# A decoder layer on one core: another order of transfers, weight pieces and far lines in the first units of attention 1

**Profile.** How to read it: one execution, slowest core, us unless ns; L and a number is a source line. 1 busy time by engine, 2 the same in 40 slices (tenths; PEclk the granted TensorE clock), 3 DMA queues, 4 the chain that set the end, 5 groups by cost and what they waited for, 6 DMA issues and landing times.

```text
span 1168.6 us, 24701 instructions
## 1 busy us (share of the span) xinstructions
PE 1104.7 (95%) x8369; PEld 512.7 (44%) x8369; DVE 893.7 (76%) x2810; ACT 815.3 (70%) x1548; POOL 584.6 (50%) x596
## 2 busy tenths in 40 slices
PE   5699999999999999978999999999889999999998
PEld 2344444444444444434422223223223666666666
DVE  3578888888788878875998998998985668565654
ACT  4466767766666666764488897888887867657563
POOL 0988888888888888865334444442322140000000
PEclk9899999999999999998999999999999999999999
DMA  7645333343333333203222222121205324234200
GB/s 223 177 109 141 97 108 86 86 124 87 86 86 88 86 86 86 65 1 87 69 72 68 71 73 62 56 76 55 60 6 184 106 72 145 91 99 136 73 19 19
DMA packets 81570, 102.86 MB, mean 88 GB/s; under 512 B 11842, under 2 KB 73026, under 8 KB 81446
## 3 DMA queue, kind: packets, MB, share of 16 engines
q1 hardware_dynamic: 81286, 100.90, 29.6%
q10 hardware_dynamic: 160, 0.39, 0.2%
HBM read 65.27 MB, written 10.68 MB: 65 GB/s over the span
## 4 chain that ended last, share of the span: by engine, by line
PE 39%; DVE 6%; ACT 5%; issue 4%; ACTq 0%
PE a_s L1498 11%; PE a_m L1484 7%; PE a_o L1417 7%; PE a_m L1367 4%; DVE a_mx L1839 4%; PE a_a L169 3%; PE a_s L1397 3%; PE a_s L1484 2%; ACT a_pt L1642 2%; PE a_s L169 1%; PE a_a L1425 1%; ACT a_osb L1648 0%; DVE a_mx L1836 0%; DVE a_junk L1836 0%; ACT a_qk L1712 0%
## 5 line engine op out<-in xcount | busy, mean ns | idle before, releaser
L1642 ACT ACTIVATE a_pt<-a_s 128x512 f32<-128x512 f32 (+1 forms) x448 | 228.9, 574 | 47.6 <-PE a_s L1397 44.6
L705 ACT ACTIVATE a_pt<-a_s 128x512 f32<-128x512 f32 x256 | 152.8, 598 | 132.3 <-DVE a_s L855 128.8
L1839 DVE TENSOR_REDUCE a_mx<-a_m 128x1 f32<-128x512 f32 x256 | 163.1, 684 | 20.6 <-PE a_m L1367 19.9
L846 DVE CUSTOM_DVE_ANT_0 a_junk<-a_m,a_rtile 128x512 f16<-128x512 f32 x256 | 167.2, 686 | 6.1 <-issue 6.1
L953 POOL TENSOR_TENSOR a_ps<-a_ps,a_pt 128x512 f32<-128x512 f32 x126 | 159.5, 1287 | 0.1
L855 DVE TENSOR_TENSOR a_s<-a_s,a_near 128x218 f32<-128x218 f32 (+1 forms) x256 | 108.1, 433 | 41.0 <-PE a_s L496 40.9
L505 PE MATMUL a_o<-a_pt,a_v 128*64 128x512 f32 x512 | 124.0, 605 | 0.0
L1836 DVE CUSTOM_DVE_ANT_0 a_junk<-a_m,a_causal 128x512 f16<-128x512 f32 (+3 forms) x256 | 113.8, 486 | 6.2 <-issue 5.8
L495 PE MATMUL a_s<-a_q,a_k 128*128 128x512 f16 x256 | 98.1, 383 | 5.5 <-ACT a_pt L705 3.7
L965 POOL TENSOR_TENSOR x_acc<-x_acc,a_part 128x256 f32<-128x256 f32 x120 | 87.2, 726 | 27.1 <-DVE x_acc L878 26.3
L496 PE MATMUL a_s<-a_q,a_k 74*128 74x512 f16 x256 | 97.9, 382 | 0.0
(11 more groups left out here) (319 smaller groups left out, 2626.1 us busy)
## 6 DMA issues: line engine op xcount, KB each, us to landing
a_rtile<-lines SPq DMA_DIRECT2D x32, 448.0 KB, 4.0
a_q<-a_nat SPq DMA_DIRECT2D x192, 64.0 KB
a_k<-a_nat SPq DMA_DIRECT2D x192, 64.0 KB
a_vy<-in_Wa SPq DMA_DIRECT2D x12, 1024.0 KB, 5.0
a_vy<-in_Wb SPq DMA_DIRECT2D x12, 1024.0 KB, 7.6
a_qk<-halves SPq DMA_DIRECT2D x40, 128.0 KB, 2.8
halves<-a_held SPq DMA_DIRECT2D x16, 256.0 KB, 2.2
halves<-a_held SPq DMA_DIRECT2D x32, 128.0 KB, 2.4
```

What stands on the lines that cost most here:

```text
L705: act.activation(pt[:, n % RING, ::-1], bank_s[j % 2][:, :], ACT.Exp, scale=SC1 / QS).then_inc(sm["act_s"], 1)
L846: dve.tensor_tensor_reduce(junk[h][:, :], bank_m[h][:, :], rtile[:, u % 3, h, qb * P:qb * P + S], -1 / MAXROW, 3e38, ALU.add, ALU.min, mx[ ...
L1642: act.activation(to, frm, ACT.Exp, scale=SC2 / QS).then_inc(sm["act_s"], 1)
L1839: dve.tensor_reduce(mx[u % 2][:, qb, to:to + 1], frm, AX.X, ALU.max).then_inc(sm["dve_b"], 1)
```

**Timings so far.**

| | before |
|---|---|
| median of 3 runs | 1172.04 us (1170.76 to 1176.7) |
| profiled execution: own time, span | 1170.33 us, 1168.6 us |
| busy in the span | PE 95%, DVE 76%, ACT 70%, POOL 50% |
| mean granted clock of TensorE | 0.991 |

**Computes.**

```python
def _L0_attn_ref(x, emb_weight, qkv_w, o_w):      # 16 heads of 64, hidden 256
    qkv = x @ qkv_w.T
    qkv = qkv.reshape(B, S, 3, N_HEAD, HEAD_DIM)
    q = qkv[:, :, 0].transpose(0, 2, 1, 3)
    k = qkv[:, :, 1].transpose(0, 2, 1, 3)
    v = qkv[:, :, 2].transpose(0, 2, 1, 3)
    bias = emb_weight[_rel_buckets(S)]             # 32 buckets of relative position
    bias = bias.transpose(2, 0, 1)[None]
    scores = jnp.einsum('bhqd,bhkd->bhqk', q, k) * scale + bias
    attn = jax.nn.softmax(scores, axis=-1)
    a = jnp.einsum('bhqk,bhkd->bhqd', attn, v)
    a = a.transpose(0, 2, 1, 3).reshape(B, S, N_HEAD * HEAD_DIM)
    return a @ o_w.T
...
x = _layernorm(x + _L0_attn_ref(...), axis=-1)     # self-attention with relative bias
x = _layernorm(x + _L0_xattn_ref(...), axis=-1)    # causal self- plus cross-attention, 16 heads of 16
x = _layernorm(x + _L0_ffn_ref(...), axis=-1)      # top 3 of 8 experts, hidden 1024
```

**Change tried.**

- Transfers: the bucket table is issued after x of batch 0 and the first two weight pieces; weight pieces 2 to 5 come before any store of lines; x of batch 1 comes before the first Toeplitz tile, x of batches 2 and 3 later, in or before the loop of units. The moves of unit 0 are issued before the far lines' store. The output weights are issued after the Toeplitz tile and near tile of unit 1, not before them.
- Weights: the first two units have pieces of one unit's width each (384 columns) instead of one piece for both (768); ScalarE and VectorE make all four, the other six stay with GpSimd.
- The keys' projection of units 0 and 1 goes to the bank that later takes the products with the values; the values' projection then needs no wait for the keys' low half.
- Far lines are spread over slots 0 and 1, and the first maxima no longer wait for all of them. Lines 0 and 1 are computed after the transposes of x, and six matmuls whose result nobody reads are put before the first projection.
- The output weights are split in four parts in slots 2 and 3 by ScalarE and VectorE, not by ScalarE and GpSimd at one go.

```diff
-        bank_l = [*bank_s, *bank_m, *bank_s, bank_m[0]]
+        bank_l = [*bank_s, *bank_m, *bank_s, bank_s[0]]
         LINE_PARTS = [(0,), (0,), (0, 1, 2)] + NT * [(0, 1)]
-        OWN_CUTS = 2
+        OWN_CUTS = 4
...
-        CUTS, CUT = 8, 2 * W_UNIT
-        w_cuts = [(n % KC, slice(n // KC * CUT, (n // KC + 1) * CUT)) for n in range(CUTS)]
-        wst = [flat[:, n * CUT:(n + 1) * CUT] for n in range(CUTS)]
+        W_SPANS = [(0, 1), (1, 2), (2, 4), (4, 6), (6, 8)]
+        w_cuts = [(k, slice(a * W_UNIT, b * W_UNIT)) for a, b in W_SPANS for k in range(KC)]
+        CUTS = len(w_cuts)
+        w_at = [sum(cut.stop - cut.start for _, cut in w_cuts[:n]) for n in range(CUTS + 1)]
+        wst = [flat[:, w_at[n]:w_at[n + 1]] for n in range(CUTS)]
...
+        WO_AT = [(2, 1), (2, 2), (3, 1), (3, 2)]
+        WO_PART = PAIRS // len(WO_AT)
...
+        FIRST = 2
+
+        def bank_of(u, i):
+
+            return bank_o if i == 1 and u < FIRST else bank_a
...
+        def far_at(t, i):
+
+            return {(0, 1): 0, (0, 2): 1, (0, 3): 2, (1, 0): 3}.get((t, i))
...
             sp.dma_start(emb, io["emb"]).then_inc(sm["ld_emb"], DMA)
-            sp.dma_start(hot, io["buckets"]).then_inc(sm["ld_bias"], DMA)
             sp.dma_start(ident[:, :], io["ident"]).then_inc(sm["ld_id"], DMA)
             load_x(0)
             load_w(0)
             load_w(1)
+            sp.dma_start(hot, io["buckets"]).then_inc(sm["ld_bias"], DMA)
+            for n in range(2, 6):
+                load_w(n)
             for c in range(3):
                 sp.dma_start(k2[c][D1:ROWS1, :, :], io["select1"]).then_inc(sm["cst"], DMA)
             sp.dma_start(second.ident16[:, :], io["ident16"]).then_inc(sm["ld_id16"], DMA)
             sp.wait_ge(sm["st_ev"], 2)
             sp.dma_start(lines16, line_r).then_inc(sm["st_r"], DMA)
-            load_w(2)
             sp.wait_ge(sm["st_ev"], 3)
             sp.dma_start(lines32, line_near).then_inc(sm["st_l"], DMA)
-            load_w(3)
+            load_x(1)
+            load_w(6)
             sp.wait_ge(sm["st_r"], DMA)
             load_toeplitz(0)
-            for b in range(1, B):
-                load_x(b)
-                if b > 1:
-                    load_w(2 * b)
-                    load_w(2 * b + 1)
-            sp.wait_ge(sm["st_ev"], 11)
-            sp.dma_start(far_lines.rearrange("k i h s -> h k i s"), far_st).then_inc(sm["st_f"], DMA)
-            sp.wait_ge(sm["st_pe"], 7)
-            sp.wait_ge(sm["st_l"], DMA)
-            load_near(0)
-            sp.wait_ge(sm["st_f"], DMA)
...
+            for n in range(7, CUTS):
+                load_w(n)
+
+            def move(u):
+                c, n = u % 3, nat[u % 2]
...
-                if u == 0:
-                    sp.dma_start(wost[:, :, :], io["o_wT"].rearrange("(h p) c -> p h c", p=P)).then_inc(sm["wo"], DMA)
+
+            move(0)
+            sp.wait_ge(sm["st_ev"], 11)
+            sp.dma_start(far_lines.rearrange("k i h s -> h k i s"), far_st).then_inc(sm["st_f"], DMA)
+            sp.wait_ge(sm["st_pe"], 7)
+            sp.wait_ge(sm["st_l"], DMA)
+            load_near(0)
+            load_x(2)
+            sp.wait_ge(sm["st_f"], DMA)
...
+                if u > 0:
+                    move(u)
                 if u + 1 < UNITS:
                     load_toeplitz(u + 1)
                 if u + 1 < PAIRS:
                     load_near(u + 1)
+                if u == 0:
+                    sp.dma_start(wost[:, :, :], io["o_wT"].rearrange("(h p) c -> p h c", p=P)).then_inc(sm["wo"], DMA)
+                if u == 1:
+                    load_x(3)
...
                 if i > 3:
-                    pe.wait_ge(sm["st_ev"], i - 3)
+                    pe.wait_ge(sm["st_ev"], i - 3 if i < 6 else 7)
...
+            def hold(times):
+
+                for _ in range(times):
+                    pe.matmul(bank_o[0:H1, :], emb16[:, 0, :], hot[:, 0:S], start=True, stop=True)
+
+            pe.wait_ge(sm["ld_id"], DMA)
+            turned.tensor(pe, x_ready, 0, 1)
             line(0)
             line(1)
-            pe.wait_ge(sm["ld_id"], DMA)
-            turned.tensor(pe, x_ready, 0, 1)
             line(2)
+            hold(6)
             turned.done(pe, 1)
...
-                        pe.wait_ge(sm["wsb"], OWN_CUTS)
+                    if u < OWN_CUTS // KC:
+                        pe.wait_ge(sm["wsb"], KC * (u + 1))
...
+                elif u >= FIRST:
                     pe.wait_ge(sm["dve_a"], 2 * u + 1)
+                elif u > 0:
+                    pe.wait_ge(sm["dve_a"], 2 * u)
...
-                    mm = pe.matmul(bank_a[:, :], w[:, k, o:o + P], x[:, k, xs], start=n == 0, stop=n == len(steps) - 1)
+                    mm = pe.matmul(bank_of(u, i)[:, :], w[:, k, o:o + P], x[:, k, xs], start=n == 0, stop=n == len(steps) - 1)
...
             def proj_v(u):
-                pe.wait_ge(sm["dve_a"], 2 * u + 2)
+                pe.wait_ge(sm["dve_a"], 2 * u + 2 if u >= FIRST else 2 * u + 1)
...
                     if u == 0:
-                        pe.wait_ge(sm["st_ev"], 11)
+                        pe.wait_ge(sm["st_ev"], 5)
...
+                    else:
+                        pe.wait_ge(sm["dve_a"], 2 * FIRST)
...
             act.activation(emb16[:, 1, :], rest, ACT.Copy).then_inc(sm["emb"], 1)
+            turned.scalar(act, 0, 1)
+            split_w(0)
+            split_w(1)
             line(0)
             line(1)
-            turned.scalar(act, 0, 1)
             line(2)
-            split_w(0)
-            split_w(1)
...
+                    if (t, i) in WO_AT:
+                        split_wo(WO_AT.index((t, i)))
...
                             store_v(t)
-                    if t == 0 and i > 0:
-                        far_line(i - 1)
-                    if (t, i) == (0, 3):
-                        far_line(3)
+                    if far_at(t, i) is not None:
+                        far_line(far_at(t, i))
...
-                    for n in {(0, 3): (2, 3), (1, 1): (4, 5), (1, 2): (6, 7)}.get((t, i), ()):
+                    for n in {(0, 2): (2, 3), (0, 3): (4, 5), (1, 1): (6, 7), (1, 2): (8, 9)}.get((t, i), ()):
...
-                    if (t, i) == (2, 0):
-                        split_wo()
...
+            def split_wo(n):
+                part = slice(n * WO_PART, (n + 1) * WO_PART)
+                dve.wait_ge(sm["woa"], n + 1)
+                dve.scalar_tensor_tensor(wolo[:, part, :], wost[:, part, :], WS, wohi[:, part, :], ALU.mult, ALU.subtract
+                                         ).then_inc(sm["wob"], 1)
...
                         low(t, i - 1)
-                    if t == 0 and i > 0:
-                        far_line(i - 1)
-                    if (t, i) == (0, 3):
-                        far_line(3)
+                    if t == 0 and far_at(t, i) is not None:
+                        far_line(far_at(t, i))
+                    if (t, i) == (0, 2):
+                        split_w(2)
+                        split_w(3)
...
+                    if t == 1 and far_at(t, i) is not None:
+                        far_line(far_at(t, i))
...
-            def split_wo():
-                pool.wait_ge(sm["woa"], 1)
-                pool.tensor_scalar(wost[:, :, :], wost[:, :, :], WS, None, ALU.mult).then_inc(sm["wob"], 1)
-                pool.wait_ge(sm["wob"], 1)
-                pool.tensor_tensor(wolo[:, :, :], wost[:, :, :], wohi[:, :, :], ALU.subtract).then_inc(sm["wob"], 1)
...
             for n in range(OWN_CUTS, CUTS):
                 split_w(n)
-            split_wo()
```

More of the change, by code:

```diff
@@ L225, in bank @@
             return ctx.enter_context(nc.psum_tensor(f"a1_{n}", [P, 512], F32))
-        sm = semaphores(nc, ctx, "a1", "x0 x1 x2 x3 w0 w1 w2 w3 near0 near1 "
+        sm = semaphores(nc, ctx, "a1", "x0 x1 x2 x3 w0 w1 w2 w3 w4 near0 near1 "
                                        "rt0 rt1 rt2 ld_id ld_bias st_pe st_ev st_r st_l st_f wo cst wsa wsb woa wob ones "
@@ L387, in sync @@
                             sp.dma_start(k2[c][0:D1, h, :], lo).then_inc(moved[c], DMA)
-                if u == 0:
-                    sp.dma_start(wost[:, :, :], io["o_wT"].rearrange("(h p) c -> p h c", p=P)).then_inc(sm["wo"], DMA)
+            move(0)
[6 more added lines that the diff above has]
+            sp.wait_ge(sm["st_f"], DMA)
+            for u in range(UNITS):
+                pair, c = u % PAIRS, u % 3
+                if u >= 3:
+                    sp.wait_ge(sm["pe_s"], 8 * (u - 3) + 8)
+                sp.dma_start(q2[c][D1 + 2:ROWS1, :, :], bass.AP(far_lines.tensor, 2 * pair * S, [[H1 * S, 2 * NT], [S, 2], [1, S]])
+                             ).then_inc(moved[c], DMA)
+                if u > 0:
+                    move(u)
                 if u + 1 < UNITS:
@@ L396, in sync @@
                         sp.dma_start(dst, io[name]).then_inc(sm["cst2"], DMA)
-                    sp.wait_ge(sm["wob"], 2)
+                    sp.wait_ge(sm["wob"], len(WO_AT))
```

(25 more changed lines are left out.)

**Predicted.** TensorE was taken to bound the steady loop. From 1172 us, 5.5 us for earlier first maxima plus 3 to 5 us from the tile's wait, less 1 us for the split, about 8 us, gave 1164 us, range 1159 to 1169.

**Outcome.** The kernel needs nearly the same time, 0.46% less.

The changed kernel took 1166.95 us (median of 13 runs, 1163.24 to 1169.65), the kernel before 1172.04 us (median of 13, 1169.56 to 1176.7). The ratio is 0.9954 with a 95% interval of 0.9941 to 0.9967, so about 5.4 us less. The profiled execution took 1166.95 us with a span of 1165.2 us and a mean granted clock of 0.986.

A forecast was written before the change was run, and what follows sets the result against it.

The forecast's parts named there:

- the first of the two large terms: Start of the first unit: its first maxima come earlier, counted as 5.5 us in the sum.
- the second: Second unit: the wait for the Toeplitz tile of unit 1 shrinks, counted as 3 to 5 us in the sum.
- TensorE bounds the loop, so a lead of the prologue reaches the end: Steady loop: TensorE has hardly any idle time there, so an earlier loop start should reach the end nearly whole.
- First maxima 5 to 6 us earlier: First unit: maxima that began at 26.32 us wait for the Toeplitz tile, not the last far line; 5 to 6 us earlier.
- the step that was given for it: First projection, at 14.40 us before: narrower weight pieces, line evacuations and bucket table out of the way, 3 us earlier.
- 3 to 5 us from the tile's wait: Second unit: Toeplitz tile of unit 1 issued some 8 us earlier, ahead of the output weights' load; gain 3 to 5 us.
- the loop had been put at 37 us: Loop start near 37 us instead of 46 us, after ScalarE's wait for the output weights gives back 2 to 3 us.
- 0 to 1 us of gain from the clock: Stretch before the loop, clock 0.72 granted over 10 us: the loss shrinks if the idle stretch shrinks, 0 to 1 us.
- the 1 us that the forecast took off for the output weights' split in the loop: In the loop: the output weights' split, now on ScalarE and VectorE, costs 1 us.
- The strongest way to the other side, x of batch 2 and 3 late with a second clock fall: Third and fourth slot: TensorE waits for late x, the clock falls again; only 2 us remain, time 1170 us.

**Why the prediction was right in its direction and range, and too large in its size.**

The forecast was 1164 us with a range of 1159 to 1169; measured were 1166.95 us, 5.1 us below the kernel before by the medians and 5.4 us by the ratio of 0.9954. It put most of its chance on a gain of over 0.5%, and the gain came out just under that. The range was met by the first of the two large terms; the second was almost absent, and the range was wide enough to hold that.

One instruction that every unit has once serves as the mark below: the four matmuls that turn a unit's maxima into rows, called the rows of that unit.

**The main cause.** The gain was made in the first 31 us, with unit 0, and not by the reordering of the tile and the output weights. The rows of unit 0 came at 30.66 us, where two traces of the kernel before had 35.67 and 34.75 us. At unit 2 the lead over the same two traces was 5.4 and 4.9 us, and over the first of them at unit 31 it was 5.65 us. From the rows of unit 0 to those of unit 2 it took 35.91 us after 36.33 and 36.67. Most of the lead is three waits of TensorE that are gone between the first projection and the first maxima: 0.85 and 0.89 us for VectorE's low halves before the keys' and the values' projection, and 1.42 us for the last far line, 3.16 us in all. The stretch took 8.26 us after 11.92 us.

**"TensorE bounds the loop, so a lead of the prologue reaches the end": right.** The lead at unit 2 came through to unit 31 nearly unchanged, 5.43 and 5.65 us. What follows unit 31 scattered by nearly 3 us between traces (667.6 to 670.3 us), which no part of the change explains.

**"First maxima 5 to 6 us earlier": right, 4.8 us, but not by the step that was given for it.** The first projection was to start 3 us earlier and started 1.14 us earlier (13.26 after 14.40), and the second trace of the kernel before has it at 13.48 us, so even this is in part scatter. Six matmuls whose result nobody reads ran from 10.57 us on in front of it, and the forecast did not count them. Without them it ran at 11.15 us, 3.25 and 2.33 us earlier than in the two traces of the kernel before, and the kernel took 1164.51 us (ratio 0.9925). The step was right but for these matmuls. The maxima won their lead after that, by the three waits above, and they did not wait for the Toeplitz tile, as the forecast had it: VectorE was at work without a gap from 21.22 us until it took the first of them at 23.03 us. The keys' projection in a bank of its own is the part that two runs support: alone in the kernel before it shortened the stretch from the first projection to the first maxima from 11.9 to 10.43 us and gave a ratio of 0.9974 (0.9958 to 0.9991), and taken out of the changed kernel it raised the ratio from 0.9954 to 0.9970, with intervals that overlap. The later far lines alone took their wait away but gave 1.0018 (1.0002 to 1.0033), no gain. The narrower weight pieces and the new order of the first transfers were not run alone, so their share of the 5 us stays open.

**"3 to 5 us from the tile's wait": the term that was mis-sized.** VectorE's wait for the Toeplitz tile of unit 1 did go, and its first maximum there came 9.1 us earlier. But the output weights' load now stood in the queue behind x of batch 2, the tile and the near tiles, with twelve moves right after it: it took 9.94 us from issue to use and not the 6.5 us that the forecast took from the old order. ScalarE waits for it in program order before its first exponential, so it stood until 39.43 us; the loop had been put at 37 us. TensorE stood 1.64 us for x of batch 2 and 2.33 us behind the exponential, and its granted clock was 0.83 and 0.66 in the two stretches of 10 us from 30 us on, after 1.00 and 0.72 before. The forecast had counted 0 to 1 us of gain from the clock; it was a loss. Of the 3 to 5 us, 0.4 to 0.8 us were left, together with the 1 us that the forecast took off for the output weights' split in the loop, which no run shows by itself. In two runs the new order showed no gain as long as ScalarE waits in slot 2. With the load put back ahead of the tile in the changed kernel the rows of unit 2 came 1.48 us earlier and the ratio was 0.9937, not above the 0.9954 of the changed kernel. With the load put behind the tile in the kernel before, VectorE's wait fell from 5.42 to 0.65 us, ScalarE's grew from 5.10 to 7.99 us, and the ratio was 1.0028; how much of that is the exchange stays open, as this kernel began 3.5 to 4.4 us later before the edit acts. With the split one slot later and the load left where it is, the first exponential came at 37.16 us, the granted clock was 1.00 up to 60 us, the rows of unit 2 came 2.9 us earlier and the kernel took 1163.39 us (ratio 0.9926). So the wait for the output weights and the six unread matmuls are what the forecast was short of: either one taken away alone gives a time within 1 us of the 1164 us that were forecast.

**The strongest way to the other side, x of batch 2 and 3 late with a second clock fall: it happened in part.** TensorE waited 1.64 us for x of batch 2 and the clock fell twice. With x of batch 2 loaded earlier and nothing else, though, the rows of unit 2 stayed at 66.58 us, because the output weights were waited for next. It was a wait behind another wait, not the one that set the time.

**What to carry to other kernels.**

When two transfers are both needed before a pipeline can go on, exchanging them moves the wait to another engine; what helped here was to move the consumer of the less urgent one later in its engine's program, 2.9 us at unit 2 for one changed list. After each wait that is taken away, look for the next one in the same slot before counting its whole length as gain. A transfer's duration taken from the old order need not hold when it is issued behind others: 6.5 us became 9.9 us.

**What the runs showed of the hardware that was not expected.**

Kernels that give TensorE the same first work begin with long matmuls for different lengths of time. The 512-column fp16 matmul took 0.61 to 0.63 us at first and 0.38 to 0.39 us later, the two durations that go with granted clocks of 0.50 (1.2 GHz) and 1.00 (2.4 GHz) later in the traces. In the kernel before the first matmul of the keys' projection of unit 0, at 18.53 us, took 0.39 us. The same matmul, and one of unit 1, in the kernel whose only edit, the later issue of the output weights' load, acts 20 us further on:

```profile
18.00 0.61 PE L447 MATMUL a_a<-xhi,a_whi 128*128 128x512 f16 x1 [0.47 <-DVE a_nat L835]
...
30.15 0.63 PE L447 MATMUL a_a<-xhi,a_whi 128*128 128x512 f16 x1
```

The windows view of that run shows a granted clock of 1.00 from 10 to 20 us beside these, so before the first fall the durations are to be believed. In two traces of the kernel before the short ones had begun by 17.6 and 18.5 us. In the traces of two other kernels that give TensorE the same work for the first 20 us (the one with the later load, and one with only the far lines later) the last long one started after 31 us, and the rows of unit 0 came at 39.2 and 39.5 us instead of 35.7 and 34.8.

The Trainium skill, page "TensorE: Matmul & The Clock Gate", section "Part 1: The HAM clock gate (the "warmup" mystery)", says that the array is throttled by default, that activity releases it, and that the same kernel can show a different number of slow matmuls from run to run. The traces agree that the first matmuls are long and that the end of this varies, with 18 us in one and 31 us in another. That it varies from run to run of one kernel no trace here shows: the two traces of the kernel before agree within 1 us, and all twelve executions of each of the two kernels with the late end took over 1173.7 us, where 22 of 29 of the kernel before in the same series took less. So the late end may belong to these two programs and not to chance; with one trace of each that stays open.

In the changed kernel and the variants that kept its keys' bank TensorE had no gap between the first line and 22 us, and in all seven of their traces the short matmuls had begun by 19 us. With the gaps back (0.47 us at 17.59 us) they were still long at 24 us in the one trace. Of the six traces with these waits between the projections, three had short matmuls by 18.5 us and three did not by 24 us. This points to the closed gaps as part of what the keys' bank is worth, but so few traces don't prove it.

A clock fall after a wait costs beyond the wait: in the changed kernel the matmuls from 40.6 to 46.3 us were long after TensorE's idle 2.33 us, and with the split one slot later, where TensorE stood 0.60 us behind the first exponential, there was no long one from 17.6 to 60 us.
